# A routed layer whose slot lists are made on the chip by one-hot products, with an indirect gather and scatter for each slot

### Which function is being tuned?

```python
x = layernorm(layernorm(h)) * gamma + beta     # one plain, one with gamma and beta
probs = softmax(x @ router_w)                  # 8 experts
topw, topi = top_k(probs, 2); topw /= topw.sum()
out = sum over the 2 chosen experts e of  topw * (silu(x @ w1[e]) @ w2[e])   # 192 -> 768 -> 192
return layernorm(h) + h + out
```

### What was edited?

Router logits are products of the rows that are not yet normalised with router weights scaled by gamma; DVE takes out mean and scale from the finished logits, with two small sums of the weights that PE forms once, much earlier in the program. ACT writes the normalised rows, and they are stored to `rows_in` twice, in token order. The place of each pair is split into slot and row in the slot, both are made one-hot by DVE, and ten products on PE add up the inverse map: which pair lies in each row of each slot. It is turned once more on PE and gives two lists, `take` and `give`. For every slot POOL issues one indirect gather from `rows_in` and one indirect scatter into `rows_out`, which lies in pair order (empty rows take row 0 and go to spare rows). Five plain transfers bring the results back. The fill of `slots_in` is gone; gamma and beta are applied when a turned slot is copied; the residual's normalisation follows the first two such copies on DVE. The diff, cut to its core:

```diff
...
-            sp_.wait_ge(padded, 1)
-            sp_.dma_start(slots_in.rearrange("(p a) d -> p (a d)", p=128).rearrange("p (k n) -> p k n", n=128),
-                          ones[:, :].rearrange("p (a n) -> p a n", a=1).to_broadcast([128, NSLOT * D // 128, 128])).then_inc(rows_filled, 16)
...
-            def load_tokens(b, slot):
-                sp_.dma_start(slx[b], slots_in[ds(128 * slot, 128), :]).then_inc(slx_loaded[b], 16)
-
-            def store_outputs(b, slot):
-                sp_.wait_ge(sly_ready, slot + 1)
-                sp_.dma_start(slots_out[ds(128 * slot, 128), :], sly[b]).then_inc(sly_stored[b], 16)
-
+            sp_.wait_ge(tk_ready, TT)
...
+            for k in range(TOPK):
+                sp_.dma_start(rows_in[TP * k:TP * (k + 1), :].rearrange("(t p) d -> p t d", t=TT), tk).then_inc(tokens_stored, 16)
...
+            for t in range(0, TT, 2):
+                m = 128 if t < TT - 1 else LAST
+                sp_.dma_start(yg[0:m, t, :, :], rows_out_t[0:m, t, :, :]).then_inc(rows_back[t], 16)
...
+            gp.wait_ge(hw_loaded, 16)
+            for k in range(2):
+                nc.gpsimd.tensor_scalar(w_rt[:, k, :], hw[:, k, W_RT:W_RT + NX], col[:, K_FG + k:K_FG + k + 1], None, MULT)
+                ins = nc.gpsimd.tensor_scalar(beta_rows[:, k, :], ones[:, :], col[:, K_FB + k:K_FB + k + 1], None, MULT)
+            ins.then_inc(router_folded, 1)
...
-            gp.wait_ge(rows_filled, 16)
-            gp.wait_ge(places_ready, 1)
-            for t, k, m, where in each_choice():
-                gp.indirect_dma_start(out=slots_in, out_offset=where, in_=tk[0:m, t, :], in_offset=None).then_inc(rows_scattered, 16)
-            for b in range(NB):
-                gp.wait_ge(sly_stored[b], 16 * NSLOT // NB)
-            for t, k, m, where in each_choice():
-                gp.indirect_dma_start(out=yg[0:m, t, k, :], out_offset=None, in_=slots_out, in_offset=where).then_inc(rows_gathered[t], 16)
+            def take_rows(slot):
+                b = slot % NB
+                if slot >= NB:
+                    gp.wait_ge(slx_turned, slot - NB + 1)
+                gp.indirect_dma_start(out=slx[b], out_offset=None, in_=rows_in, in_offset=bass.IndirectOffsetOnAxis(ap=take[:, slot:slot + 1], axis=0)).then_inc(slx_loaded[b], 16)
+            def give_rows(slot):
+                gp.wait_ge(sly_ready, slot + 1)
+                gp.indirect_dma_start(out=rows_out, out_offset=bass.IndirectOffsetOnAxis(ap=give[:, slot:slot + 1], axis=0), in_=sly[slot % NB], in_offset=None).then_inc(sly_stored[slot % NB], 16)
+            gp.wait_ge(tokens_stored, 16 * TOPK)
+            gp.wait_ge(lists_ready, 1)
+            for slot in range(NB):
+                take_rows(slot)
+            gp.wait_ge(lists_ready, 2)
+            for slot in range(NSLOT):
+                if slot + NB < NSLOT:
+                    take_rows(slot + NB)
+                give_rows(slot)
...
+                act.wait_ge(h_rows_turned, t + 1)
+                A(hT[0:H, :, 128 * t:128 * (t + 1)], ps[3 + t % 2][0:H, 0:256].rearrange("p (k t) -> p k t", k=2), ACT.Copy).then_inc(hT_saved, 1)
+            act.wait_ge(tk_scale, 1)
+            for t in range(TT):
+                A(tk[:, t, :], hB[:, t, :], ACT.Identity, scale=rs[3][:, TT + t:TT + t + 1], bias=shift_t[:, t:t + 1]).then_inc(tk_ready, 1)
             act.wait_ge(rt_shift, 1)
-            A(rt[1], rt[0], ACT.Exp).then_inc(rt_exp, 1)
+            A(gate, gate, ACT.Exp).then_inc(rt_exp, 1)
...
+            for t in range(1, TT, 2):
+                act.dma_start(yg[:, t, :, :], rows_out_t[:, t, :, :]).then_inc(rows_back[t], 16)
...
+            V.scalar_tensor_tensor(out=shift_t, in0=mv[:, 0:TT, 0], scalar=-1.0, in1=rs2, op0=MULT, op1=MULT).then_inc(tk_scale, 1)
...
+            dve.wait_ge(router_folded, 3)
+            link(V.tensor_tensor(mean_sum, mv[:, 0:TT, 0:1].to_broadcast([128, TT, NX]), each_tile(rt_add[:, 0:NX]), MULT))
+            dve.wait_ge(logit_done, 1)
+            link(V.tensor_tensor(lg, ps[5][:, 0:TT * NX].rearrange("p (t e) -> p t e", t=TT), mean_sum, SUB))
+            link(V.tensor_tensor(lg, lg, wide(rs2), MULT))
+            link(V.tensor_tensor(lg, lg, each_tile(rt_add[:, NX:2 * NX]), ADD))
+            for t in range(TT):
+                ins = V.max(top[:, t, :], lg[:, t, :])
+            link(ins)
+            V.tensor_tensor(gate, top[:, :, 0:TOPK], top[:, :, 0:1].to_broadcast([128, TT, TOPK]), SUB).then_inc(rt_shift, 1)
+            for t in range(TT):
+                ins = V.max_index(ridx[:, t, :], top[:, t, :], lg[:, t, :])
+            link(ins)
+            dve.wait_ge(routed_padded, 2)
+            link(V.tensor_tensor(rt[3][:, :, 0:TOPK], ridx[:, :, 0:TOPK], lookup(S_OFF, TT).rearrange("p (t a) -> p t a", a=1).to_broadcast([128, TT, TOPK]), ADD))
...
+            link(V.tensor_tensor(pair, iota, rt[3][:, :, 0:TOPK].rearrange("p t (k a) -> p k t a", a=1).to_broadcast([128, TOPK, TT, NX]), ALU.is_equal))
+            V.tensor_tensor(seg[:, 0:NX * (TT + 1)].rearrange("p (e t) -> p e t", e=NX)[:, :, 1:TT + 1], pair[:, 0].rearrange("p t e -> p e t"), pair[:, 1].rearrange("p t e -> p e t"), ADD).then_inc(chosen, 1)
+            dve.wait_ge(chosen, 1)
+            V.tensor_tensor_scan(before, lookup(S_SEG, NX * (TT + 1)), seg[:, 0:NX * (TT + 1)], 0.0, MULT, ADD).then_inc(chosen, 1)
...
+            link(V.tensor_scalar(tiles_of, ranks[:, :, TT], HALF_TILE, MAGIC, ADD, ADD))
...
+            link(V.tensor_tensor(pair, pair, rt[7].rearrange("p (a t) e -> p a t e", a=1).to_broadcast([128, TOPK, TT, NX]), MULT))
+            link(V.tensor_reduce(place, pair.rearrange("p k t e -> p (k t) e"), AX, ADD))
+            link(V.tensor_scalar(place_hi, place, -HALF_TILE, MAGIC, ADD, ADD))
+            link(V.scalar_tensor_tensor(out=place_lo, in0=place_hi, scalar=MAGIC, in1=place, op0=SUB, op1=SUB))
...
+            link(V.tensor_tensor(at_hi, lookup(S_HI, NSLOT).rearrange("p (a n) -> p a n", a=1).to_broadcast([128, NJ, NSLOT]), place_hi.rearrange("p (j a) -> p j a", a=1).to_broadcast([128, NJ, NSLOT]), ALU.is_equal))
+            link(V.tensor_tensor(at_hi, at_hi, lookup(S_ID, NJ).rearrange("p (j a) -> p j a", a=1).to_broadcast([128, NJ, NSLOT]), MULT))
+            for j in range(NJ):
+                V.tensor_scalar(at_lo[:, j, :], lookup(S_LO, 128), place_lo[:, j:j + 1], None, ALU.is_equal).then_inc(lo_ready, 1)
+            link(V.tensor_tensor(slot_cmp, first_tile[0:1, 1:NX].rearrange("p (a e) -> p a e", a=1).to_broadcast([1, NSLOT, NX - 1]), slot_no.rearrange("p (s a) -> p s a", a=1).to_broadcast([1, NSLOT, NX - 1]), ALU.is_le))
+            V.tensor_copy(slot_expert, slot_f).then_inc(slots_known, 1)
+            dve.wait_ge(list_step, 1)
+            V.tensor_copy(held, ps[7][0:NSLOT, 0:128]).then_inc(list_step, 1)
+            dve.wait_ge(list_step, 3)
+            V.tensor_scalar(take, ps[0][:, 0:NSLOT], -1.0, 0.0, ADD, MAX).then_inc(lists_ready, 1)
...
-                V.tensor_copy(slT[n][0:H], ps[n][0:H, 0:256].rearrange("p (k t) -> p k t", k=2)).then_inc(slT_ready, 1)
+                for k in range(2):
+                    ins = V.tensor_scalar(slT[n][0:H, k, :], ps[n][0:H, 128 * k:128 * (k + 1)], col[0:H, K_FG + k:K_FG + k + 1], col[0:H, K_FB + k:K_FB + k + 1], MULT, ADD)
+                ins.then_inc(slT_ready, 1)
...
+            dve.wait_ge(tk_ready, TT)
+            for ins in normalise(first_norm, [hB[:, t, :] for t in range(TT)], 128, 0, TT):
+                pass
+            link(ins)
+            link(V.tensor_tensor(hB, hB, first_norm, ADD))
...
+            def turn_rows(t):
+                pe.wait_ge(h3_added, t + 1)
+                if t >= 2:
+                    pe.wait_ge(hT_saved, t - 1)
+                for k in range(2):
+                    ins = tr(ps[3 + t % 2][0:H, k * 128:(k + 1) * 128], hB[:, t, k * H:(k + 1) * H], ident)
+                ins.then_inc(h_rows_turned, 1)
+            def route(t):
+                pe.wait_ge(hT_saved, t + 1)
+                for k in range(2):
+                    ins = mm(ps[5][:, t * NX:(t + 1) * NX], hT[:, k, 128 * t:128 * (t + 1)], w_rt[:, k, :], start=(k == 0), stop=(k == 1))
+                if t == TT - 1:
+                    ins.then_inc(logit_done, 1)
+            turn_rows(0)
+            pe.wait_ge(routed_padded, 1)
             for t in range(TT):
+                if t + 1 < TT:
+                    turn_rows(t + 1)
+                route(t)
+            NE6 = NX * (TT + 1)
+            mm(ps[6][:, 0:NE6], tri, seg[:, 1:NE6 + 1], start=True, stop=False)
+            pe.wait_ge(chosen, 2)
+            mm(ps[6][:, 0:NE6], one_tile, before, start=False, stop=True).then_inc(ranked, 1)
+            for j in range(TOPK * TT):
+                pe.wait_ge(lo_ready, j + 1)
+                ins = mm(ps[7][0:NSLOT, 0:128], at_hi[:, j, :], at_lo[:, j, :], start=(j == 0), stop=(j == TOPK * TT - 1))
+            ins.then_inc(list_step, 1)
+            pe.wait_ge(list_step, 2)
```

(160 more changed lines are left out.)

32 lines of the change are left out of this document (9 added, 23 removed).

### What does the profiler show before the change?

One profiled execution on the slowest core, in us unless ns is written; L12 is line 12 of the kernel. 1 busy time (PEld: TensorE's weight loads), 2 busy tenths in 40 slices (PEclk: granted clock), 3 DMA queues, 4 the chain that ended last, 5 costly groups with the idle time before them and its releaser, 6 DMA issues.

```text
span 533.0 us, 7571 instructions
## 1 busy us (share of the span) xinstructions
PE 360.7 (68%) x2818; PEld 266.2 (50%) x2818; DVE 221.7 (42%) x539; ACT 117.3 (22%) x264; POOL 79.6 (15%) x123
## 2 busy tenths in 40 slices
PE   6878992186676566666558968776945059999950
PEld 5646771163444233222234545444745059999940
DVE  2355568973111010000128578999975101111103
ACT  1023340022111110001100377558011002211200
POOL 4004324500000000007002000000050510000024
PEclk9979997587999887687877989998975559999985
DMA  8999600004999999999940000000000769999613
GB/s 340 431 423 432 235 2 1 0 0 152 407 426 430 425 432 427 427 433 428 390 106 7 26 1 0 1 0 2 0 0 1 229 174 280 272 278 281 188 37 85
DMA packets 23990, 109.35 MB, mean 205 GB/s; under 512 B 3804, under 2 KB 15196, under 8 KB 19740
## 3 DMA queue, kind: packets, MB, share of 16 engines
q1 hardware_dynamic: 22508, 106.96, 53.7%
q0 software_dynamic: 896, 1.77, 1.1%
q10 hardware_dynamic: 560, 0.28, 0.2%
HBM read 103.29 MB, written 5.26 MB: 204 GB/s over the span
## 4 chain that ended last, share of the span: by engine, by line
PE 46%; DVE 18%; DMA 17%; issue 6%; ACT 6%; POOL 4%; SPq 2%; POOLq 0%; DVEq 0%; ACTq 0%
PE ps L1349 8%; DMA ring<-in_w2q_dram 7%; DMA ring<-in_w1q_dram 7%; PE ps L1361 6%; DVE ring L897 5%; PE ps L1207 4%; PE ps L1193 4%; PE ps L1060 3%; PE ps L1231 2%; DVE ring L890 2%; PE ps L1082 2%; SPq L283 2%; POOL slots_in L465 2%; PE ps L1101 1%; DVE ar L677 1%
## 5 line engine op out<-in xcount | busy, mean ns | idle before, releaser
L1207 PE MATMUL ps<-ring,ar 128*32 128x192 f32 x768 | 45.4, 399 | 25.4 <-ACT ar L542 15.1
L1193 PE MATMUL ps<-ring,ar 128*32 128x384 f32 x384 | 42.1, 579 | 18.6 <-DMA ring<-in_w1q_dram 16.5
L1207 PEld LDWEIGHTS ps<-ring,ar 128*32 128x32 f32 x768 | 31.9, 131 | 35.5 <-DMA ring<-in_w2q_dram 16.5
L1349 PE MATMUL ps<-ring 128*128 128x128 f32 x384 | 47.6, 283 | 0.0
L1349 PEld LDWEIGHTS ps<-ring 128*128 128x128 f32 x384 | 46.2, 199 | 0.2 <-issue 0.2
L828 DVE TENSOR_TENSOR ar<-ps,b 128x384 f32<-128x384 f32 x16 | 8.9, 558 | 70.0 <-PE ps L1197 70.0
L1293 PE MATMUL ps<-ring,cst 128*128 128x288 f32 x96 | 27.7, 436 | 12.9 <-DVE ring L903 12.9
L1361 PE MATMUL ps<-ring 128*128 128x192 f32 x192 | 33.7, 326 | 0.0
L1193 PEld LDWEIGHTS ps<-ring,ar 128*32 128x32 f32 x384 | 14.3, 124 | 38.4 <-issue 38.2
L1013 DVE COPY ring<-ps 128x192 f32<-128x192 f32 x16 | 5.7, 358 | 63.7 <-PE ps L1361 63.7
L897 DVE TENSOR_TENSOR_SCAN ring<-ring 128x1152 f32<-128x1152 f32 x12 | 30.6, 2550 | 2.4 <-ACT ring L605 2.4
(11 more groups left out here) (220 smaller groups left out, 608.4 us busy)
## 6 DMA issues: line engine op xcount, KB each, us to landing
ring<-in_w1q_dram SPq DMA_DIRECT2D x16, 2304.0 KB, 30.4
ring<-in_w2q_dram SPq DMA_DIRECT2D x16, 2304.0 KB, 34.2
ring<-in_f_dram SPq DMA_DIRECT2D x32, 576.0 KB, 7.5
ring<-in_patches_dram SPq DMA_DIRECT2D x3, 576.0 KB, 5.8
slots_in<-ones SPq DMA_DIRECT2D x1, 1536.0 KB, 38.7
ring<-slots_in SPq DMA_DIRECT2D x16, 96.0 KB, 5.8
slots_out<-ring SPq DMA_DIRECT2D x16, 96.0 KB, 6.5
ring<-in_scan_w_dram SPq DMA_DIRECT2D x1, 1358.5 KB, 22.7
```

The source lines that it names most:

```text
L1193: ins = mm(ps[s % 2][32 * j:32 * j + 32, 0:NFT * 128], XSq[s % 2][:, a, c, :], w1s[s][:, a, c, fh * NFT * 128:(fh + 1) * NFT * 128], start ...
L1207: ins = mm(ps[4 + s % 2][32 * q:32 * q + 32, 0:D], hg[:, t, g0:g0 + 2, :].rearrange("p g b -> p (g b)"), w2s[s][:, q, fh * NFT + t, :], st ...
L1349: ins = mm(ps[bank + 2 * (b % 2)][:, c * 128:(c + 1) * 128], f1s[b][:, k, f * 128:(f + 1) * 128], slT[b % 2][:, k, :], start=(k == 0), sto ...
```

### What were the times without the change?

| | us |
|---|---|
| median of 3 runs | 534.21 |
| lowest, highest run | 532.84, 534.51 |
| span of the profiled execution | 533.0 |
| PE busy in it | 360.7 (68%) |
| DVE busy | 221.7 (42%) |
| ACT busy | 117.3 (22%) |
| POOL busy | 79.6 (15%) |

### Faster or slower?

Run time went down by 4.0%.

The changed kernel takes 512.45 us (median of 4 runs, 511.46 to 516.27) against 534.36 us before (4 runs beside them): a ratio of 0.9596, 95% interval 0.9557 to 0.9636. The profiled execution spans 511.0 us against 533.0. The prediction was 511 us.

What follows compares the result with a forecast made beforehand. The routed layer was taken as bound by a serial chain, then PE, then a serial chain again. An 18 us earlier first slot plus 5 to 6 us at the end, about 23.5 off 534.2, gave 511 us, range 503 to 519.

Steps and rivals of the forecast that it cites:

- the logits would be ready when the statistics end: Before the routing arithmetic: logit products run beside the statistics, so DVE goes on at about 397 us instead of 405.25.
- the longer arithmetic with the one-hot rows: Routing arithmetic on DVE and PE: estimated 12 us instead of 10.0, so lists at about 409 us.
- one gather needs 1 us to start and 4.0 to land: Before the first slot: only one gather must land, not ten scatters; about 1 us to start, 4.0 us to land.
- the first slot is turned at about 414 us: Start of the slots on PE: first turn at about 414 us, 18 us earlier than 432.12.
- the slots stay on PE's pace: The 16 slots: PE still sets their pace, about 5.06 us each, 81.0 us up to the last copy.
- POOL's two transfers fit into a slot's 5.06 us: Inside each slot: POOL's two indirect transfers each fit into the slot's 5.06 us.
- its strongest way to a slower time: Slots: indirect transfers contend with weight loads, 5.06 to 6.6 us each, 25 us in all, about 536 us; slower: chance 0.03.
- the end shrinks from 19.9 to 14 us: After the last copy: one scatter, five plain loads and additions, about 14 us instead of 19.9, saving 5 to 6.
- half a microsecond more was forecast for the scan's weights: In the scan, ahead of the routed layer: a longer load of its weights may cost half a microsecond.

### Why was the prediction right, and where its terms were off?

The main cause of the gain is that two series of ten indirect transfers and the wait for the normalised rows left the serial chain before and after the slots, while the slots themselves take no less time (83.9 us against 81.0). Counted in the two profiled executions, the logits come 9.5 us sooner, the first slot starts 8.6 us sooner after the finished places or lists, and the end is 7.4 us shorter; against that stand 2.1 us of longer arithmetic and 2.9 in the slots. Two runs put a piece back, and a third puts a like one in. With the logits made behind the statistics again the kernel took 521.55 us instead of 512.45. With ten indirect gathers at the end it took 522.94, and the stretch behind the last copy grew from 12.5 to 20.8 us (19.9 in the kernel before). With ten more indirect gathers ahead of the first slot it took 527.95, and the first turn, counted from the first addition to the residual, came at 42.05 us, where the kernel before has it at 42.97 and the changed kernel at 27.06. That third run keeps the slot's own gather and has its ten land beside the weights of four slots, so its 15.5 us are not that piece's share of the gain.

- That the logits would be ready when the statistics end, so that DVE goes on at about 397 us instead of 405.25: right, and a little better. DVE read them without a wait at 394.15 us; from the first addition that is 9.5 us sooner, where the prediction counted 8.
- That the longer arithmetic with the one-hot rows takes an estimated 12 us instead of 10.0: right, 12.15.
- That one gather needs 1 us to start and 4.0 to land, 5 us from the finished lists to the first turn: this term was mis-sized. The stretch took 8.30 us; from the gather's issue to PE's first turn 7.41 us passed. The 4.0 came from scatters that ran beside the weight loads of two slots; here the loads of four slots are issued between 404.46 and 409.99 us, around the gather's issue at 407.19. With the weights of slots 1 to 3 held back it was 3.90 us from issue to turn. The view of the DMA queues (packets, MB, share of the 16 engines; q1 carries SP's transfers, q0 POOL's) shows where the wait lies, first from 407.19 to 412.6 us, then from 412.6 to 414.6:

```profile
q1 hardware_dynamic: 343, 1.54, 100.3%
...
q1 hardware_dynamic: 119, 0.52, 75.4%
q0 software_dynamic: 71, 0.18, 30.2%
```

  For 5.4 us none of POOL's packets moved while 1.54 MB of weights did; then both queues moved together and the gather landed. The Trainium skill, page "DMA: Bandwidth & Descriptors", section "Queues, rings and completion order", says that each DMA engine takes turns between the queues that have work, a packet at a time. The two queues moving together after 412.6 us agree with it; the 5.4 us in front of that do not follow from it, and what held the gather back in them no run shows.
- That the first slot is turned at about 414 us: 414.60, the early logits and an earlier start making up for the slow gather. Of that, 1.6 us lie in front of the layer. Putting the fill back moved this start by 0.65 us only, and the profiled starts of the eight kernels spread over 1.8 us, so the change is not shown to have earned it.
- That the slots stay on PE's pace, 81.0 us: this step failed. They took 83.9. The view by windows over the stretch from first turn to last copy, before and after:

```profile
432.12:513.12 81.00, 80.78 (x608) 79.02 (x608) 11.32 (x32) 15.68 (x32) 0.00 (x0) 0.97 0.85 240
...
414.60:498.50 83.90, 81.56 (x608) 79.57 (x608) 18.84 (x53) 15.70 (x32) 26.48 (x27) 0.95 0.83 229
```

  PE stood idle 2.3 us instead of 0.2: 1.4 in front of the second slot's turn, because the second gather was late too, and 0.9 inside the stage, in waits for rows. It was also busy 0.8 us longer, half of that in the first slot's products with the up weights (5.33 us instead of 4.93), which ran at a granted clock of 0.50 (1.2 GHz) up to 422 us. The prediction held that POOL's two transfers fit into a slot's 5.06 us; their issues do, with 2.0 us, but they land 7.7 and 6.7 us after it. Issuing the gathers one slot earlier, on top of the held weights, removed the waits for rows inside the stage, but waits for weights took their place and the stretch stayed at 84.8 us (84.2 without). So it is likely not the one indirect gather but the transfers as a whole that hold PE, with a DMA share of 1.0 and 249 to 284 GB/s; no run takes transfers away to show it. The prediction named contention as its strongest way to a slower time; it is there, but the slots grew by 2.9 us and not by 25.
- That the end shrinks from 19.9 to 14 us: right in kind, and better, 12.5.

So the sum came close in part by luck, because errors cancelled: the gather 3.3 and the slots 2.9 us longer than forecast stand against 1.2 at the logits, 1.5 at the end and 2.1 in front of the layer (1.6 us less where half a microsecond more was forecast for the scan's weights), and the spans differ by 22.0 us where 23.5 was forecast. What stays open is why the transfers did not hold PE back in the kernel before, at the same DMA share. That kernel had the weights of the first two slots loaded while its scatters ran, but such a head start is not enough: with ten more gathers ahead of the first slot, the weights of all four buffers were there before the first turn, and the slots still took 83.4 us, with PE idle for 1.9 of them against 0.2 in the kernel before.

### What carries over to other kernels?

A series of small indirect transfers issued from one queue costs its issue time in sequence (here 1.25 to 1.27 us each) whenever something waits for the last of them. Turning the map around, so that each consumer waits for one transfer only, takes the series off the chain even if the number of transfers grows (here from 20 indirect ones to 32). Before an earlier start is booked in full, look at the next stage's transfers: here the first slot started 17.5 us sooner, and its 16 slots then took 2.9 us longer. Holding back the weights of slots 1 to 3 brought the first product forward by another 4.3 us and, in one profile, the last copy by 3.15, of which the median of the runs shows 1.2.

### What did the runs show of the hardware that was not expected?

- The same indirect gather of 128 rows of 768 B landed, counted from its issue to PE's turn, after 7.4 us beside the weight loads of four slots, after 3.9 us beside those of one, and after 3.6 us when they were done. Ten gathers back at the end of the layer, with little beside them but the stores of the output, landed in 2.6 us (median).
- The DMA engines were full at very different rates. In the expert stage of the changed kernel (140 to 180 us) the DMA share was 1.01 at 429 GB/s; in the slot stage, from 444 to 484 us, it was 0.99 to 1.03 at 263 to 284 GB/s:

```profile
140.00:180.00 40.00, 28.55 (x440) 18.80 (x444) 4.90 (x12) 6.30 (x13) 1.74 (x5) 0.96 1.01 429
...
444.00:454.00 10.00, 10.00 (x82) 9.93 (x81) 2.04 (x6) 2.26 (x5) 4.23 (x5) 1.00 0.99 284
454.00:464.00 10.00, 9.46 (x73) 8.88 (x72) 2.16 (x6) 1.59 (x4) 3.93 (x5) 1.00 1.03 263
```

- The early logits kept PE's clock up. In the changed kernel the granted clock was 1.00 (the 2.4 GHz level) from 388 to 394 us, where PE turns the rows and forms the logits straight behind the scan's last products; with the logits behind the statistics PE had stood idle for about 6 us, the granted clock was 0.50 (1.2 GHz) from 396 to 403.5 us, and a pair of row turns took 0.64 us instead of 0.40. That is part of why the run with the late logits lost 7.9 us at the logits and not the 5.5 expected of it.
